# Row maxima and variance sums on ScalarE, w_q . q weighed on GpSimd, in the cross step of a decoder layer

### What is the reference?

```python
cq = jnp.einsum('bcd,bqd,d->bcq', c, q, w_cq) + b_cq
s = (c @ w_c + b_c)[:, :, None] + (q @ w_q + b_q)[:, None, :] + cq
a = jax.nn.softmax(s, axis=2)
c2q_att = jnp.einsum('bcq,bqd->bcd', a, q)
b_att = jax.nn.softmax(jnp.max(s, axis=2), axis=1)
q2c_att = jnp.einsum('bc,bcd->bd', b_att, c)[:, None, :]
z = jnp.concatenate([c, c2q_att, c * c2q_att, c * q2c_att], axis=-1) @ W_l.T + b_l
x = _layernorm(x + z)          # mean, variance, (x - m) / sqrt(v + eps)
```

### Which lines change?

The sign and constant of the row maxima (`smax`) and the two sums of variance and eps (`veps`) become ScalarE instructions, placed in its order as shown. GpSimd multiplies qT by w_q and adds the two halves of the contraction into `q_sum`; TensorE multiplies this once with a matrix of ones. The rows filled with w_q are gone.

```diff
@@ cross_constants (GpSimd, attention stage)
+                    chain(pool.memset(cst["eps"][:], EPS))
-                    for k in range(KT):
-                        chain(pool.tensor_scalar(cst["wq_rows"][:, k, :], cst["ones"][:], cst["vec3"][:, 2, k:k + 1], ...
@@ load_qT (SyncE)
-                    after(sp, scores_done, b - 2)
+                    after(sp, wq_q_done, b - 2)
@@ scores (TensorE)
-                    for k in range(KT):
-                        pe.matmul(s_ps, cst["wq_rows"][:, k, :], qT[t % 2][:, k, :].unsqueeze(1).broadcast_to([P, CT, NQ]),
-                                  start=(k == 0), stop=False)
+                    after(pe, wq_q_done, t)
+                    pe.matmul(s_ps, cst["ones"][:], q_sum[:].unsqueeze(1).broadcast_to([P, CT, NQ]), start=True, stop=False)
@@ ScalarE, after the rounding of we_hi
+                    if live(t):
+                        act.wait_ge(z_mean_done, t + 1)
+                        after(act, z_rstd_done, t - 1)
+                        act.activation(veps[0][:], mv[0][:, :, 1], ACT.Identity, bias=cst["eps"][:]).then_inc(z_var_done, 1)
@@ ScalarE, after y2
+                    if live(t - 3):
+                        after(act, r3_mean_done, t - 3)
+                        after(act, r3_rstd_done, t - 4)
+                        act.activation(veps[1][:], mv[1 + (t - 3) % 2][:, :, 1], ACT.Identity, bias=cst["eps"][:])\
+                            .then_inc(r3_var_done, 1)
                     if live(t + 2):
                         after(act, neg_smax_done, t + 2)
                         after(act, turned_done, t + 1)
+                        act.activation(smax[:], neg_smax[:], ACT.Identity, scale=-1.0, bias=const[:]).then_inc(smax_done, 1)
                         for ct in range(CT):
                             ins = act.activation(a_sb[:, ct, :], s_ps[:, ct, :], ACT.Exp, bias=neg_smax[:, ct:ct + 1],
@@ VectorE: row_max, the statistics of z, those of r3
-                    dve.tensor_scalar(smax[:], neg_smax[:], -1.0, const[:], ALU.mult, ALU.add).then_inc(smax_done, 1)
-                        dve.tensor_scalar(veps[0][:], mv[0][:, :, 1], EPS, None, ALU.add).then_inc(z_var_done, 1)
-                        dve.tensor_scalar(veps[1][:], mv[n][:, :, 1], EPS, None, ALU.add).then_inc(r3_var_done, 1)
@@ GpSimd
+                def weigh_q(t):
+                    pool.wait_ge(qT_in[t % 2], 16 * (t // 2 + 1))
+                    after(pool, scores_done, t - 1)
+                    pool.tensor_tensor(q_scaled[:], qT[t % 2][:], vec3[:, 2, :].unsqueeze(2).broadcast_to([P, KT, NQ]),
+                                       ALU.mult).then_inc(q_scaled_done, 1)
+                    after(pool, q_scaled_done, t)
+                    pool.tensor_tensor(q_sum[:], q_scaled[:, 0, :], q_scaled[:, 1, :], ALU.add).then_inc(wq_q_done, 1)
+
+                weigh_q(0)
@@ GpSimd, after the low half of we, ahead of the power for r3
+                    if live(t + 3):
+                        weigh_q(t + 3)
```

More of the change, by code:

```diff
@@ L98, in decoder_layer @@
         cst["const"] = sb("const", [P, 1])
-        cst["wq_rows"] = sb("wq_rows", [P, KT, P])
+        cst["eps"] = sb("eps", [P, 1])
         cst["ones"] = sb("ones", [P, P])
@@ L652, in cross_constants @@
                         chain(pool.tensor_tensor(part, part, ident[:], ALU.add))
-                    for k in range(KT):
-                        chain(pool.tensor_scalar(cst["wq_rows"][:, k, :], cst["ones"][:], cst["vec3"][:, 2, k:k + 1], None,
-                                                 ALU.mult))
                     chain(pool.tensor_tensor(cst["const"][:], cst["consts"][:, 0:1], cst["consts"][:, 1:2], ALU.add))
@@ L716, in cross_and_tree @@
         g_mat = sb("g_mat", [P, KT, NQ])
+        q_scaled = sb("q_scaled", [P, KT, NQ])
+        q_sum = sb("q_sum", [P, NQ])
         c_nat = [sb(f"c_nat{u}", [P, CT, D]) for u in range(2)]
@@ L775, in cross_and_tree @@
         z_done = [sem(f"z_done{ct}") for ct in range(CT)]
+        q_scaled_done, wq_q_done = sem("q_scaled_done"), sem("wq_q_done")
         z_stats_done, z_mean_done, z_var_done = sem("z_stats_done"), sem("z_mean_done"), sem("z_var_done")
@@ L1086, in row_max @@
                     dve.tensor_reduce(neg_smax[:], s_ps, AX.X, ALU.max, negate=True).then_inc(neg_smax_done, 1)
-                    after(dve, neg_smax_done, t)
-                    after(dve, turned_done, t - 1)
-                    dve.tensor_scalar(smax[:], neg_smax[:], -1.0, const[:], ALU.mult, ALU.add).then_inc(smax_done, 1)
                 def rest_of_y2(t):
@@ L1138, in _ @@
                         ins.then_inc(z_mean_done, 1)
-                        dve.wait_ge(z_mean_done, t + 1)
-                        dve.tensor_scalar(veps[0][:], mv[0][:, :, 1], EPS, None, ALU.add).then_inc(z_var_done, 1)
                     if live(t + 1):
@@ L1153, in _ @@
                         ins.then_inc(r3_mean_done, 1)
-                        after(dve, r3_mean_done, b)
-                        after(dve, r3_rstd_done, b - 1)
-                        dve.tensor_scalar(veps[1][:], mv[n][:, :, 1], EPS, None, ALU.add).then_inc(r3_var_done, 1)
                         if b == L - 1:
```

### What does the profiler show before the change?

How to read it: one execution, slowest core, us unless ns; L and a number is a source line. 1 busy time by engine, 2 the same in 40 slices (tenths; PEclk the granted TensorE clock), 3 DMA queues, 4 the chain that set the end, 5 groups by cost and what they waited for, 6 DMA issues and landing times. The chain is left out here.

```text
span 1320.1 us, 44421 instructions
## 1 busy us (share of the span) xinstructions
PE 1270.8 (96%) x19156; PEld 1122.3 (85%) x19156; DVE 938.4 (71%) x2159; ACT 578.0 (44%) x1180; POOL 434.5 (33%) x419
## 2 busy tenths in 40 slices
PE   7899999999999999999999999996799999999995
PEld 5788888888888888888888888885799999999995
DVE  3566666666666666666666666684399999999997
ACT  3333323323233232332323323221588888888882
POOL 0121212111021110211102111010367777777785
PEclk9999999999999999999999999997799999999998
DMA  5001111110111101101011010111112222222211
GB/s 183 18 20 41 36 49 34 27 34 20 41 34 26 35 19 42 34 24 38 19 42 34 22 38 18 27 47 48 36 30 60 64 64 64 64 64 64 62 43 41
DMA packets 57513, 56.16 MB, mean 43 GB/s; under 512 B 9283, under 2 KB 51686, under 8 KB 57318
## 3 DMA queue, kind: packets, MB, share of 16 engines
q1 hardware_dynamic: 57046, 52.80, 13.8%
q10 hardware_dynamic: 272, 0.52, 0.1%
HBM read 36.51 MB, written 16.78 MB: 40 GB/s over the span
## 5 line engine op out<-in xcount | busy, mean ns | idle before, releaser
L645 POOL TENSOR_TENSOR prob<-prob,rowinv 128x512 f32<-128x512 f32 x64 | 67.4, 1054 | 476.9 <-DVE rowinv L528 476.9
L283 PE MATMUL proj_ps<-xT_hi,w_hi 128*128 128x512 f32 x512 | 208.4, 407 | 10.9 <-DVE w_lo L563 9.5
L535 DVE STREAM_TRANSPOSE probT<-prob 32x512 f32<-32x512 f32 x256 | 180.0, 703 | 40.3 <-POOL prob L645 37.7
L283 PE MATMUL proj_ps<-xT_hi,w_lo 128*128 128x512 f32 x512 | 201.1, 393 | 0.0
L283 PE MATMUL proj_ps<-xT_lo,w_hi 128*128 128x512 f32 x512 | 200.3, 391 | 0.0
L347 PE MATMUL o_ps<-wo_hi,vecT_hi 128*128 128x256 f32 x512 | 144.7, 283 | 5.9 <-DVE vecT_lo L584 5.9
L347 PE MATMUL o_ps<-wo_hi,vecT_lo 128*128 128x256 f32 x512 | 144.4, 282 | 0.0
L347 PE MATMUL o_ps<-wo_lo,vecT_hi 128*128 128x256 f32 x512 | 144.2, 282 | 0.0
L436 ACT ACTIVATE prob<-prob 128x512 f32<-128x512 f32 x64 | 40.4, 632 | 222.9 <-DVE prob L519 222.9
L514 DVE TENSOR_REDUCE rowmax<-score_ps 128x16 f32<-128x512 f32 x64 | 44.3, 692 | 110.5 <-PE score_ps L316 110.4
L283 PEld LDWEIGHTS proj_ps<-xT_hi,w_hi 128*128 128x128 f32 x512 | 96.6, 189 | 30.4 <-issue 11.7
(11 more groups left out here) (161 smaller groups left out, 3340.8 us busy)
## 6 DMA issues: line engine op xcount, KB each, us to landing
x_cols<-in_xT_dram SPq DMA_DIRECT2D x16, 512.0 KB, 4.1
x_res<-in_x_rows_dram SPq DMA_DIRECT2D x64, 128.0 KB, 2.1
y_rows<-y_nat SPq DMA_DIRECT2D x256, 32.0 KB, 1.6
c_nat<-y_rows SPq DMA_DIRECT2D x32, 256.0 KB, 2.7
out_dram<-y SPq DMA_DIRECT2D x64, 128.0 KB, 1.8
cqT<-in_ctxT_dram SPq DMA_DIRECT2D x32, 77.0 KB, 2.5
q_nat<-in_ctx_dram SPq DMA_DIRECT2D x32, 77.0 KB
qT<-in_L_attn_Wkv_dram SPq DMA_DIRECT2D x2, 512.0 KB, 8.3
```

What stands on the lines that cost most here:

```text
L283: ins = pe.matmul(dst[:], w[:, j, k, cols], t[:, k, :], start=(m == 0), stop=(m == 5))
L535: ins = dve.transpose(probT[b * L:(b + 1) * L, :, (b % 2) * L:(b % 2 + 1) * L], prob[b * L:(b + 1) * L, :, :])
L645: pool.tensor_tensor(prob[:], prob[:], rowinv[:].unsqueeze(2).broadcast_to([P, NH, L]), ALU.mult).then_inc(prob_done, 1)
```

### How long did it take before?

| | us |
|---|---|
| median of 3 runs (lowest, highest) | 1320.03 (1319.99, 1321.85) |
| profiled execution, its own time | 1322.01 |
| profiled execution, span of the trace | 1320.1 |
| TensorE busy, whole span | 1270.8 (96%) |
| VectorE, ScalarE, GpSimd busy, whole span | 938.4, 578.0, 434.5 |
| TensorE, VectorE, ScalarE, GpSimd busy between 1100 and 1200 us | 100.0, 93.1, 82.2, 79.3 |

### What was expected?

TensorE was taken to bound each 11.36 us step; 0.26 us less gives 11.10 us, and some loss to GpSimd or the exponential gives 11.16 us. Over 32 steps that is 6.4 us less: 1313.5 us, 1310.5 to 1319.5 us in 8 of 10.

### Did it help?

The kernel now needs 1.9% more time.

The changed kernel takes 1345.72 us (median of 6 runs, 1344.31 to 1347.5) against 1320.88 us for the kernel before, measured beside it: the ratio is 1.019, with a 95% interval from 1.0179 to 1.020. It is 24.8 us slower. The profiled execution has a span of 1342.5 us.

A forecast was written before the change was run, and what follows sets the result against it.

The forecast's parts named there:

- One fp32 product less saves TensorE 0.26 us a step: On TensorE, one of two products with the w_q rows goes: 0.26 us a step, at most 8.2 us over 32 steps.
- The weighing costs GpSimd 0.95 us a step: On GpSimd, a 154-column product (0.52 us) and a 77-column sum (0.36 us), with the wait between them some 0.95 us.
- The power for z starts 0.85 us later after we: On GpSimd, the power waits for ScalarE to round we_hi (0.6 us) and make veps (0.25 us): 0.85 us more idle.
- GpSimd's loop of 11.06 us is level with TensorE's 11.10 us: GpSimd's loop, 9.26 + 0.95 + 0.85 = 11.06 us, level with TensorE's 11.10 us; some gain lost, step 11.16 us.
- The added idle time of 0.85 us: On GpSimd, the wait of the power for z, counted as 0.85 us more in GpSimd's loop.
- The strongest way to a slower kernel: GpSimd closing its loop too late: weighing 1.5 us, loop 11.61 us, time 1328 us; slower kernel given 0.09.

### Why was the prediction wrong?

The prediction was 1313.5 us, with 1319.5 us as the upper end of its range; the changed kernel took 1345.7 us against 1320.9 us before.

The main cause of the 24.8 us: a VectorE instruction of two elements a partition, the shift of z's layer norm, can't finish before a long GpSimd instruction, the low half of w (`w_lo`), has ended. The sum of variance and eps that went to ScalarE makes GpSimd's power for z 0.84 us later, and `w_lo`, next in GpSimd's order, with it. So shift, which waits out 1.24 us in place of taking 0.15 us, ends 4.22 us in place of 3.44 us after the start of `we`, GpSimd's sum ahead of that power, from which a step is counted here; ScalarE's y2 (the normalised z) and then TensorE's next z come behind it, and a step grows from 11.36 to 12.11 us. With the mean and variance of z in PSUM, and nothing else changed, the instruction took 0.16 us, inside a `w_lo` as late as before, and the kernel 1327.0 us in place of 1345.7 us; with the product q read from PSUM too it took 1312.0 us.

The prediction took these steps:

- *One fp32 product less saves TensorE 0.26 us a step, 8.2 us in all.* Right in size: with both waits of VectorE out of the way the step was 11.07 us, 0.29 us less than before, and the kernel 9.3 us faster. But the saving could not be had while shift stood behind `w_lo`: with the one sum put back on VectorE and all the rest kept, TensorE waited 0.20 us a step for y2 and the step was 11.28 us.
- *The weighing costs GpSimd 0.95 us a step.* Somewhat too much: 0.79 us, from the start of the product (1133.15) to the next instruction (1133.94).
- *The power for z starts 0.85 us later after we, since ScalarE rounds we_hi and makes veps (variance plus eps) first.* Right in size: 2.23 us after the start of we in place of 1.39 us, 0.84 us.
- *GpSimd's loop of 11.06 us is level with TensorE's 11.10 us, so the step is 11.16 us.* GpSimd's loop held nothing up: with both inputs in PSUM it still idled 0.40 us a step ahead of we, with all the added work in it.
- *The added idle time of 0.85 us is a matter of GpSimd's own loop.* This is the step that failed. The power is followed on GpSimd by `w_lo`, and on VectorE by shift, which ends only with `w_lo`; behind shift come y2 and TensorE's next z, and of that chain nothing was said. In the kernel before, y2 ended at 1133.27 and TensorE's weight load for z started at 1133.37, 0.10 us behind it, where a load that has to wait for y2 starts 0.05 us behind it (1133.08 and 1133.03 in the changed kernel): the chain had some 0.05 us to spare. The later power alone would have been borne: in the kernel with both inputs in PSUM it starts 2.18 us after the start of we, nearly as late as in the changed one, and shift ends 3.09 us after it, earlier than before the change (3.44 us); TensorE was busy all the time. And standing behind `w_lo` alone costs no time against the kernel before: with the sum put back on VectorE shift took 0.60 us, ended with `w_lo` 3.37 us after the start of we, and the kernel took 1317.2 us. The two together make the loss.
- *The strongest way to a slower kernel is a longer weighing.* The wrong one. Moving the sum of variance and eps alone, with no weighing, took 1345.8 us; with that sum put back and the weighing kept the kernel took 1317.2 us.

The sign of it stood in the trace of before: among VectorE's instructions of one and the same size, 128x2, shift took 0.15 us, veps of the last layer norm 0.49 us and smax (the row maxima with their constant) 0.83 us, and the long ones ended within 0.02 us of a GpSimd instruction. A duration that doesn't follow from the size of the operand can be a wait in disguise. That shift itself was short says little: it stood in VectorE's order right behind this veps, which had already waited for the end of `w_lo`. The change took veps away from in front of shift and made `w_lo` later, so the wait showed in shift and reached TensorE.

The Trainium skill, in its page "SBUF — State Buffer", section "Who interferes with whom", says that a VectorE instruction with two SBUF inputs contends with a GpSimd instruction that reads SBUF, that one in a two-port mode contends with GpSimd too, that whichever issues first makes the other block fully, and that a VectorE instruction with at most one SBUF input, outside the two-port modes, does not contend. By that rule shift, with mv and rstd in SBUF, ends with w_lo: the trace agrees (1131.98 and 1131.96). By the same rule shift with its mean in PSUM runs at once; the run agrees (0.16 us within w_lo). The page "VectorE: DVE Perf Modes", section "Why PSUM operands drop a tier", says that an operand in PSUM rules out the two-port mode, which needs both SBUF read ports. That q was in this mode no run shows, but its times agree: 1.36 and 0.94 us behind c_lo when it read SBUF, 0.22 us within c_lo when it read PSUM.

What stays open: holding GpSimd's `w_lo` until shift is done cured shift, and still the kernel took 1341.3 us, with q now in the time of `c_lo`, the low half of c on GpSimd. q took 1.13 us longer there, and the step (12.30 us) was 1.23 us longer than with both inputs in PSUM (11.07 us); with only shift's input in PSUM it was 0.71 us and 0.65 us. So q can be nearly all of the rest, but this isn't shown: a kernel that holds `w_lo` and has only q in PSUM wasn't tried.

### What carries over to other kernels?

Before moving an instruction, follow every later instruction that hangs on it to the bottleneck engine, those included that only stand behind it in an engine's order. Ask which GpSimd instruction will be running when each small VectorE instruction starts, and when it will end: where the durations of equal sizes differ, look for a GpSimd instruction that ends with the long ones. Where a small VectorE instruction on the critical chain stands behind GpSimd, try one of its inputs in unused columns of PSUM; here that, done for two instructions, turned a loss of 24.8 us into a gain of 9.3 us with no instruction added. A cure by a further wait shifts the engines against each other, and here the next instruction of the kind paid for it (1341.3 us).

### What did the runs show of the hardware?

- Two kinds of VectorE instruction on 128x2 elements waited for GpSimd: a scalar_tensor_tensor with both inputs in SBUF, and a tensor_scalar from SBUF to SBUF. Alone they took 0.15 to 0.23 us. Where they ran into a GpSimd tensor_tensor of 128x512 on SBUF they took 0.37, 0.49, 0.60, 0.83, 0.94, 1.24 or 1.36 us in the steps looked at, and each time the end was within 0.03 us of GpSimd's. At one and the same size of operand, then, the duration ran from 0.15 to 1.36 us.
- Others of about this size ran at their own length inside such a GpSimd instruction: in the kernel with both inputs in PSUM shift took 0.16 us and q 0.22 us, and in the changed kernel a tensor_scalar of 128x4 from SBUF into PSUM took 0.15 us from 1132.13, inside `we_lo` (1131.92, 1.27 us).
- The start that the trace gives doesn't tell which of two comes first when they are this close. In the kernel before, shift began 0.02 us before `we_lo` (1132.07 and 1132.09) and took 0.15 us, as in all 24 of its instances between 1010 and 1285 us; in the kernel with `w_lo` held, q began 0.03 us before `c_lo` (1146.11 and 1146.14) and took 1.36 us. That shift gets through there because it stands right behind a veps that has just been let go is a guess; it wasn't tried.
- Not every GpSimd instruction on SBUF holds VectorE up. In the changed kernel, VectorE's tensor_tensor that makes the last leaves, with both inputs in SBUF, ran from 1135.29 for 0.43 us inside the first tensor_scalar of y3, the last layer norm, on GpSimd (1134.75, 1.23 us), and its shortest and longest instances were 0.424 and 0.426 us. By the rule that the Trainium skill states in "SBUF — State Buffer", section "Who interferes with whom", one of the two should block; here the measurement decides. The pair isn't free of each other either: in the kernel before, the second tensor_scalar of y3 began 0.01 us after the leaves (1135.34 and 1135.33) and took 1.46 us in place of 1.23 us. Why it is held at its start and holds nothing up in its middle wasn't tried.
